# MLP tiles, half of V and four output tiles made in pairs by halves of rows, with single units of scores among the pieces

## The diff under test

- Tiles of the filler are made two at a time. Each full contraction of 128 rows is cut into rows 0 to 63 and 64 to 127, as separate matmuls that alternate between the two halves of the array. In turn 0 the first tile gets its rows 0 to 63 and the second tile its rows 64 to 127; in turn 1 the other way round. Turn 1 starts after a wait on the last matmuls of turn 0 (`turn_made`).
- A pair is cut into pieces (two a turn for F1 and V, four for F2), and after chosen pieces one single unit S follows. Units S have banks 0 to 3, the filler banks 4 to 7.
- Three units ST (0, 1, 2) go among the pieces of the second F2 pair, with their exponentials; the rows of maxima that they need are sent by a queue of ScalarE, and the rows of ones are sent before the second half of the stacked q and k.
- ScalarE and GpSimd split w2 ahead of the first gelu; gelu starts when a pair is made; the tanh, gate and bias steps have places of their own in the list. Output tiles 4 and 5 are interleaved.

```diff
+BEHIND = {("RV", 0): [("MROWS",)], ("R1", 5): [("TANH", 2), ("TANH", 3)]}
+PARTS = {"R1": 2, "RV": 2, "R2": 4}
+MID_ST = {2: [("ST", 0), ("TANH", 0)], 4: [("ST", 1), ("TANH", 1)], 6: [("ST", 2)]}
+S_PLAN = [("R1", 0, (3,)), ("R1", 1, (1, 2, 3)), ("R1", 2, (1, 3)), ("R1", 3, (1, 2, 3)), ("RV", 0, (1, 3)),
+          ("R2", 0, (0, 2, 3, 5, 6)), ("R2", 1, (0, 1, 3, 5, 7)), ("R1", 4, (1, 2, 3)), ("R1", 5, (1, 3)),
+          ("R1", 6, (1, 2, 3)), ("R1", 7, (1, 2, 3))]
...
-PAIRS = ([(j, b) for half in range(2) for j in range(2) for b in (2 * half, 2 * half + 1)]
+PAIRS = ([(0, 0), (0, 1), (1, 0), (0, 2), (0, 3), (1, 1), (1, 2), (1, 3)]
...
+def members(kind, p, *part):
+    if kind == "RV":
+        return [("V", 1, 0), ("V", 1, 1)]
+    return [({"R1": "F1", "R2": "F2"}[kind], n) + (part if kind == "R2" else ()) for n in (2 * p, 2 * p + 1)]
+def pieces(kind, p):
+    return [(kind, p, turn, part) for turn in range(2) for part in range(PARTS[kind])]
...
-    ffn = [("F2", u, part) for u in range(TT) for part in range(4)]
-    filler = [("F1", n) for n in range(FC)] + [("V", 1, p) for p in range(2)]
-    filler += ffn[:4 * TT // 2] + [("F1", n) for n in range(FC, 2 * FC)]
     units = [("S", w) for w in range(2 * GROUPS)]
-    for ahead in (4, 2, 3, 3, 4, 4, 4, 3, 2, 3, 2):
-        order += [filler.pop(0) for _ in range(ahead)] + [units.pop(0) for _ in range(min(3, len(units)))]
-    assert not filler and not units
+    for kind, p, behind in S_PLAN:
+        for n, piece in enumerate(pieces(kind, p)):
+            order.append(piece)
+            if n in behind:
+                order.append(units.pop(0))
+            if (kind, p) == ("R2", 1):
+                order += MID_ST.get(n, [])
+        order += members(kind, p, 3) + BEHIND.get((kind, p), [])
+    assert not units
...
-    order += f2(4, 0, 1) + st(0) + f2(4, 2, 3) + f2(5, 0) + st(1) + f2(5, 1, 2, 3) + st(2) + pv(0, 1, 2)
-    order += st(3) + [("TURN", 0, 0)] + f2(6, 0, 1, 2, 3) + st(4) + pv(3, 4, 5)
-    order += st(5) + [("TURN", 1, 0), ("TURN", 0, 1)] + f2(7, 0, 1, 2, 3) + st(6) + pv(6, 7, 8)
-    order += st(7) + [("TURN", 1, 1), ("GATE",)] + pj(0, 1) + fin(0, 1) + pv(9) + st(8) + pv(10, 11)
+    order += f2(4, 0, 1, 2) + f2(5, 0) + st(1) + f2(5, 1, 2) + f2(4, 3) + f2(5, 3)
+    order += st(2) + [("TANH", 4), ("TANH", 5)] + bias(0, 1) + pv(0, 1, 2) + [("GATE", 4), ("GATE", 5)]
+    order += st(3) + [("TURN", 0, 0)] + bias(2, 3) + f2(6, 0, 1, 2, 3) + st(4) + [("TANH", 6)] + pv(3, 4, 5)
+    order += st(5) + [("TURN", 1, 0), ("TURN", 0, 1)] + bias(4, 5) + [("GATE", 6)] + f2(7, 0, 1, 2, 3)
+    order += st(6) + [("TANH", 7)] + pv(6, 7, 8)
+    order += st(7) + [("TURN", 1, 1), ("GATE", 7)] + bias(6, 7) + pj(0, 1) + fin(0, 1) + pv(9) + st(8) + pv(10, 11)
...
-                    home[s] = (2 * (s[1] % 3), 2 * (s[1] % 3) + 1)
+                    home[s] = (2 * (s[1] % 2), 2 * (s[1] % 2) + 1)
                 elif kind == "ST":
-                    home[s] = (2 * ((s[1] + 2) % 3), 2 * ((s[1] + 2) % 3) + 1)
+                    home[s] = ((0, 1), (2, 3), (6, 7))[s[1] % 3] if s[1] >= 3 else (4, 5)
...
+                if q == 1:
+                    sp.wait_ge(ones_ready, 1)
+                    for par in range(2):
+                        sp.dma_start(ks[64 * par + STK:64 * par + STM, :, :].bitcast(f32)
+                                     .rearrange("p h (b t) -> p (h b) t", t=SQ),
+                                     ones[0:2, None, :].to_broadcast([2, HP * B, SQ])).then_inc(ones_rows, 16)
...
-            def early_gate(u):
+            def early_sum(u):
...
+            for n, fs in enumerate((slice(0, 4), slice(4, 8))):
+                pool.wait_ge(w2_hi, n + 1)
+                nc.gpsimd.tensor_tensor(w2s[:, fs, 1, :], w2_in_place[:, fs, 1, :], w2s[:, fs, 0, :].bitcast(f32),
+                                        ALU.subtract).then_inc(w2_lo, 1)
             for n in range(2 * FC):
-                if n in (3, 4):
-                    pool.wait_ge(w2_hi, n - 2)
-                    fs = slice(4 * (n - 3), 4 * (n - 3) + 4)
-                    nc.gpsimd.tensor_tensor(w2s[:, fs, 1, :], w2_in_place[:, fs, 1, :], w2s[:, fs, 0, :].bitcast(f32),
-                                            ALU.subtract).then_inc(w2_lo, 1)
                 if n == FC:
-                    early_gate(0)
-                    early_gate(1)
                     split_maxima(0)
-                    early_gate(2)
+                    for u in range(2):
+                        early_sum(u)
+                    for u in range(2):
+                        early_gate(u)
                     split_maxima(1)
-                    early_gate(3)
+                    for u in range(2, 4):
+                        early_sum(u)
                 pool.wait_ge(h_hi, n + 1)
                 nc.gpsimd.tensor_tensor(hTl[:, n % FC, :], hG[:, n % FC, :], hTh[:, n % FC, :].bitcast(f32),
                                         ALU.subtract).then_inc(h_lo, 1)
+            for u in range(2, 4):
+                early_gate(u)
...
-                    act.wait_ge(v_made, n_v + 1)
+                    act.wait_ge(v_made, n_v + 1 if h == 0 else 4)
...
+                        act.wait_ge(w2_in, 16)
+                        for fs in (slice(0, 4), slice(4, 8)):
+                            nc.scalar.activation(w2s[:, fs, 0, :], w2_in_place[:, fs, 1, :], ACT.Copy).then_inc(w2_hi, 1)
                         act.wait_ge(bias_in, 48)
                         act.wait_ge(xt_made, B)
-                    if n_f1 in (3, 4):
-                        act.wait_ge(w2_in, 16)
-                        fs = slice(4 * (n_f1 - 3), 4 * (n_f1 - 3) + 4)
-                        nc.scalar.activation(w2s[:, fs, 0, :], w2_in_place[:, fs, 1, :], ACT.Copy).then_inc(w2_hi, 1)
                     if n_f1 == FC:
                         act.wait_ge(f2_made, TT // 2)
-                    if n_f1 == FC + 6:
                         act.wait_ge(wp_in, 128)
                         act.wait_ge(stacked[1][0], 192)
                         act.wait_ge(stacked[1][1], 192)
                         nc.scalar.activation(wph[:], wps[:], ACT.Copy).then_inc(wp_hi, 1)
-                    act.wait_ge(f1_made, n_f1 + 1)
+                        nc.scalar.activation(rc[0:1, 0, 0:1], b1s[0:1, 0:1], ACT.Gelu)
+                    act.wait_ge(f1_made, 2 * (n_f1 // 2) + 2)
...
+                elif s[0] == "MROWS":
+                    maxima_rows(act, act, 0)
+                elif s[0] == "TANH" and s[1] < EARLY:
+                    u = s[1]
+                    act.wait_ge(yh_pool, u + 1)
+                    if u >= 2:
+                        act.wait_ge(gate_part, u - 1)
+                    nc.scalar.activation(th[:, u % 2, :], sums_of(u)[:, 0], ACT.Tanh).then_inc(th_done, 1)
+                elif s[0] == "TANH":
+                    u = s[1]
+                    act.wait_ge(yh_done, u - EARLY + 1)
+                    if u >= EARLY + 2:
+                        act.wait_ge(gate_done, u - EARLY - 1)
+                    else:
+                        act.wait_ge(gate_pool, u - 1)
+                    nc.scalar.activation(th[:, u % 2, :], yh[:, u % 2, :], ACT.Tanh).then_inc(th_done, 1)
+                elif s[0] == "F2" and s[1] < EARLY:
...
+                elif s[0] in PARTS:
+                    kind, p, turn, part = s
+                    both = members(kind, p, 0)
+                    if (turn, part) == (0, 0):
+                        for one in both:
+                            wait_free(one)
+                    if (turn, part) == (1, 0):
+                        n_turn += 2
+                        pe.wait_ge(turn_made, n_turn)
+                    first, end = (turn, part) == (0, 0), part == PARTS[kind] - 1
+                    if kind == "R1":
+                        pe.wait_ge(w1_hi, 2)
+                        todo = [(kc, a, b) for a, b in ((0, 0), (1, 0), (0, 1)) for kc in range(KC)]
+                        todo = todo[3 * part:3 * part + 3]
+                        if part == 0:
+                            pe.wait_ge(w1_lo, 1)
+                        if part == 1:
+                            pe.wait_ge(w1_lo, 2)
+                        made = f1_made
+                    elif kind == "RV":
+                        todo = [(kc, a, b) for a, b in ((0, 0), (1, 0), (0, 1)) for kc in range(KC)]
+                        made = v_made
+                    else:
+                        pe.wait_ge(h_lo, FC * (p // 2) + 2 * part + 2)
+                        pe.wait_ge(w2_lo, 2)
+                        todo = [(fc, low) for fc in (2 * part, 2 * part + 1)
+                                for low in ((0, 1) if fc < FC - 1 else (1, 0))]
+                        made = f2_made
+                    for n, item in enumerate(todo):
+                        for half in range(2):
+                            one = both[turn ^ half]
+                            rows = slice(64 * half, 64 * half + 64)
+                            if kind == "R1":
```

(110 more changed lines are left out.)

## The computation

```python
x = L0_attn_query                                  # (4, 256, 256): 1024 tokens of 256
xn = _layernorm(x)
mixed = xn @ Wqkv.T                                # 16 heads of 16: q, k, v
attn = softmax(einsum('gqd,gkd->gqk', q, k) * 0.25)
s = einsum('gqk,gkd->gqd', attn, v) @ Wproj.T + bproj
h = gelu(xn @ proj1.T + proj1_bias)                # 1024 hidden
g = silu(h @ proj2.T + proj2_bias)
return x + s * g
```

## Baseline

| what | value |
|---|---|
| time, median of 3 runs | 120.58 us (120.48 to 120.94) |
| the profiled execution: its own time, its span | 120.94 us, 119.2 us |
| TensorE busy | 113.9 us (96%) |
| VectorE, ScalarE, GpSimd busy | 84.2, 74.2, 71.0 us |
| granted TensorE clock | 1.00 in every window read |
| chain that ended last | TensorE 90%, DMA 4% |
| maxima of scores on VectorE | 32 reductions, 1216 ns each, 37.3 us |
| exponentials on ScalarE | 32, about 1026 ns each |
| F1: gelu and high part on ScalarE, low part on GpSimd | 682, 633, 1293 ns a tile |

### Its profile

One profiled execution on the slowest core, in us unless ns is written; L12 is line 12 of the kernel. 1 busy time (PEld: TensorE's weight loads), 2 busy tenths in 40 slices (PEclk: granted clock), 3 DMA queues, 4 the chain that ended last, 5 costly groups with the idle time before them and its releaser, 6 DMA issues.

```text
span 119.2 us, 2560 instructions
## 1 busy us (share of the span) xinstructions
PE 113.9 (96%) x930; PEld 88.5 (74%) x930; DVE 84.2 (71%) x158; ACT 74.2 (62%) x109; POOL 71.0 (60%) x92
## 2 busy tenths in 40 slices
PE   6989999999999999999999999999999999999980
PEld 5589998887878988888768777776775867566660
DVE  0789994530997889989899498305855838998861
ACT  4064696469978302331296979899868888799000
POOL 4227679009999904777979759699604341517471
PEclk9999999999999999999999999999999999999999
DMA  3999945555665455310000004400000000020213
GB/s 127 292 343 391 321 140 202 180 200 202 204 208 199 130 195 204 104 30 10 7 12 4 0 0 173 186 7 8 11 0 0 0 6 0 9 85 2 86 56 123
DMA packets 9633, 13.27 MB, mean 111 GB/s; under 512 B 2453, under 2 KB 4885, under 8 KB 9493
## 3 DMA queue, kind: packets, MB, share of 16 engines
q1 hardware_dynamic: 9332, 12.85, 32.2%
q10 hardware_dynamic: 288, 0.26, 0.7%
HBM read 5.51 MB, written 1.05 MB: 55 GB/s over the span
## 4 chain that ended last, share of the span: by engine, by line
PE 90%; DMA 4%; ACT 1%; DVE 1%; SPq 1%; issue 0%
PE bank L799 39%; PE bank L908 14%; PE bank L925 12%; PE bank L889 9%; PE bank L875 8%; PE bank L905 6%; DMA wqkv_raw<-wqkv 4%; PE bank L936 1%; PE bank L832 1%; SPq L327 1%; ACT wqh L511 1%; DVE bank L768 0%; DVE fin L779 0%; ACT xTh L520 0%
## 5 line engine op out<-in xcount | busy, mean ns | idle before, releaser
L688 DVE TENSOR_REDUCE negm<-bank 128x4 f32<-128x1024 f32 x32 | 37.3, 1216 | 9.9 <-PE bank L875 9.9
L452 POOL TENSOR_TENSOR hTl<-hG,hTh 128x512 fp32r<-128x512 f32 x16 | 20.4, 1293 | 8.7 <-ACT hTh L565 8.3
L908 PE MATMUL bank<-w2s,hTh 128*128 128x512 f32 x64 | 23.7, 410 | 0.0
L576 ACT ACTIVATE PT<-bank 128x1024 f32<-128x1024 f32 x16 | 15.4, 1026 | 2.8 <-PE bank L889 2.7
L905 PE MATMUL bank<-w2s,hTl 128*128 128x256 f32 x64 | 16.6, 280 | 0.0
L908 PEld LDWEIGHTS bank<-w2s,hTh 128*128 128x128 f32 x64 | 11.7, 188 | 3.1
L561 ACT ACTIVATE hG<-bank,b1s 128x512 f32<-128x512 f32 x16 | 10.9, 682 | 3.5 <-PE bank L799 3.4
L905 PEld LDWEIGHTS bank<-w2s,hTl 128*128 128x128 f32 x64 | 12.1, 188 | 0.5
L889 PEld LDWEIGHTS bank<-qs,ks 50*128 50x128 f32 x128 | 8.4, 185 | 3.8 <-issue 1.4
L889 PE MATMUL bank<-qs,ks 50*128 50x256 f32 x128 | 11.0, 299 | 0.0
L875 PEld LDWEIGHTS bank<-ks,qs 48*128 48x128 f32 x128 | 8.3, 185 | 3.2 <-issue 2.8
(11 more groups left out here) (96 smaller groups left out, 228.7 us busy)
## 6 DMA issues: line engine op xcount, KB each, us to landing
qs<-stage SPq DMA_DIRECT2D x24, 128.0 KB, 2.8
ks<-stage SPq DMA_DIRECT2D x24, 128.0 KB, 2.8
xs<-x SPq DMA_DIRECT2D x4, 256.0 KB, 4.6
w_raw<-w SPq DMA_DIRECT2D x1, 1024.0 KB, 7.9
w_in_place<-w SPq DMA_DIRECT2D x1, 1024.0 KB, 10.6
xb<-x SPq DMA_DIRECT2D x1, 1024.0 KB, 5.7
wqkv_raw<-wqkv SPq DMA_DIRECT2D x3, 256.0 KB, 5.3
out<-fin SPq DMA_DIRECT2D x6, 128.0 KB, 1.7
```

What stands on the lines that cost most here:

```text
L452: nc.gpsimd.tensor_tensor(hTl[:, n % FC, :], hG[:, n % FC, :], hTh[:, n % FC, :].bitcast(f32), ALU.subtract).then_inc(h_lo, 1)
L576: nc.scalar.activation(exp_of(w), scores_of(*s), ACT.Exp).then_inc(exp_done, 1)
L688: nc.vector.tensor_reduce(negm[:, j, :, s[1] % 2, b, :], scores_of(*s), axis=AX.X, op=ALU.max, negate=True).then_inc(max_done, 1)
L908: m = nc.tensor.matmul(bank_of("F2", u, 0), hTh[:, fc, c:c + P], w2s[:, fc].rearrange("p a e -> p (a e)"), start=fc == 0, stop=fc == FC - 1)
```

## Timing with the edit

| | before | after |
|---|---|---|
| time, median of 4 runs | 120.53 us (120.45 to 120.94) | 118.73 us (118.45 to 119.02) |
| the profiled execution: time, span | 120.94, 119.2 us | 119.02, 117.1 us |

A forecast was written before the change was run, and what follows sets the result against it. TensorE was taken to bound the kernel, busy 42.99 of 43 us in the mixed part. Seams -4.5, early ST units -0.5, turns +1.7, stalls +0.5 gave -2.8 us: 117.7 us, range 116.2 to 119.8.

The forecast's parts named there:

- Seams between full matmuls and units of scores: TensorE, mixed part: each of eleven groups pays 0.21 us plus 0.20 on the first full matmul behind it; 4.5 us saved.
- Pairs of 64-row matmuls cost what one full matmul did: TensorE's filler: if halves of rows overlap as for scores, a pair costs one full matmul and the seams go.
- feared 10% on the filler: Slower side: 512-column pairs with twice the weight loads don't overlap fully; 10% on some 36 us, 121.5 us; slower 0.11.
- Eleven turns: TensorE's filler pairs: each turn waits for turn 0's last matmul, estimated 0.15 us each, 1.7 us lost in all.
- Two score buffers and VectorE's reductions: Two buffers rather than three, reductions of 1.2 us, three units per 3.5 us: may stall TensorE about 0.5 us in sum.
- Three early units of transposed scores: Three ST units among the filler pieces save a twelfth seam's worth, about 0.4 to 0.6 us; 0.5 in the sum.
- the relief: Late part: ScalarE's 33.63 of 42 us falls by three exponentials, so the gain should reach the end; no size given.

## Looking back

### Why the prediction was right, and where its sum was off

The forecast was 117.7 us, 2.8 below the kernel before; measured was 118.73, 1.8 below. The direction and the mechanism held; the sum was a microsecond too good.

**Seams between full matmuls and units of scores, forecast 4.5 us for eleven groups: the mechanism held, ten of the eleven went.** That they went is the main cause of the outcome. With halves of rows a unit of four matmuls takes 0.24 us among the filler and nothing besides. With the same list and full rows the kernel took 130.16 us, 11.4 more than changed, and each unit then cost 0.37 us of switching, near the 0.41 of the forecast. The forecast counted all eleven, but the stretch in halves must be entered and left once: 0.38 us stay, 0.2 in the middle part and the rest just outside it.

**Pairs of 64-row matmuls cost what one full matmul did: nearly.** Twelve half matmuls of 512 columns take 1.39 us where six full ones took 1.36 to 1.39. The feared 10% on the filler, which would have made the kernel slower, did not come (its own terms add up to 121.4 us, not 121.5). But of the middle part, from the first matmul of the filler to the first of output tile 4, about 0.8 us was in no term: 4.5 less 1.35 for turns and 0.4 for a wait would be 2.75, and without the 0.72 us of the three early units of transposed scores the middle shrank by 2.0, from 48.2 to 46.2. About 0.3 of that is the remaining seam: 0.2 in the changed middle, and 0.1 that before, too, fell behind the middle's end. Another 0.35 is the unit at 0.24 and not 0.23 us (35 units); the last 0.1 was not isolated.

**Eleven turns, the waits before a pair's halves are swapped, at 0.15 us, 1.7: slightly too dear.** In the trace the first, with no unit ahead of it, costs 0.35 and each other 0.10, 1.35 in sum. Without the swap and its waits (and so with wrong sums) the middle was only 0.2 us shorter, since TensorE then waited 1.47 us idle for a DMA. No run shows the 1.35 as time won.

**Two score buffers and VectorE's reductions, 0.5 us of stalls: the step that failed.** TensorE never waited for VectorE's maxima. The forecast had a group of three units every 3.5 us, less than three reductions take (3.65); in the trace of before the groups follow each other 3.9 us apart or more. TensorE waited elsewhere, for about twice as much: 0.4 us at 56 us for the stacked k, the copy of k that the scores read (up to 1.2 idle in another execution), because the slow transfers of ones now go ahead of it (with these on another queue the wait for k went, but one of 0.4 us for a bank came in its place and the time stayed, 118.80 us), and 0.66 at 101 us for VectorE, two of whose steps took 0.94 us in place of 0.42 beside GpSimd's bias steps. Neither was in the forecast. With one bias step moved out of the way both steps took 0.42 again, the second wait went, and 0.3 us of the late part with it.

**Three early units of transposed scores, 0.4 to 0.6 us for one seam group: under-sized.** In the trace they add 0.72 in the middle and take about 1.5 from the late part, 0.8 net. But with them put back late, and the ones and maxima sent in the old order, the kernel took 120.89 us, as slow as before the change. TensorE had gained 2.3 us in the middle and gave it all back, most of it in waits for ScalarE, which ends its gelus only 0.7 us earlier, then loads a table for 1.28 us and takes 0.92 us an exponential. The forecast named the relief, three exponentials fewer for ScalarE in the late part, but gave it no price and put only a seam in the sum. Without it the rest of the change gains nothing.

By the two traces the sum is: middle -2.0 and +0.72, late -1.5 and +0.66, together -2.1, which is 119.2 to 117.1 us of span; the medians differ by 1.8.

### What to carry to other kernels

Where small contractions in halves of rows stand among full ones, count the switches in the chain of waits: the unit's excess and the long first matmul behind it, here 0.4 us for each pair. Cutting the full matmuls into two 64-row halves that feed two tiles removes them, all but the one at the ends of the stretch, at the price of one short wait per pair of tiles: 0.10 us with other work in front of it, 0.35 without. When the bounding engine gains, look at once at what the next engine must have finished by then: work of that engine taken early was worth 2.2 us here, where the seam it saved was priced at 0.5.

### What the runs showed of the hardware

- 64-row matmuls in alternate halves of rows, on different banks, go in pairs at the pace of one full matmul, 0.23 us at 512 columns and 0.12 at 256, with twice the weight loads.
- A VectorE step with two inputs in SBUF took 0.94 us instead of 0.42 when it started just after a GpSimd step that also reads SBUF, and ended 0.28 after that one.
- One change from full rows to halves and back cost 0.37 us, over 35 of them; between 64-row and 48-row matmuls in halves it was next to nothing (a unit took 0.24 us, and 0.23 is its share inside a group of three).
- A transfer of 64 KB out of two partitions, twice, came with six transfers of 128 KB behind them issued in 7.1 us in place of 3.8. Sent from another queue the slow stretch moved with them (7.7 us).
